# A default row read from the table by index, in place of a default copied into each gather buffer

## The chip, the cores and the metric

One core of one Trainium2 chip runs the whole program. The metric is device time in microseconds of one execution, the median of several runs.

## The reference, cut to what matters

A graph of N = 50,000 nodes with 256 features and E = 25,000 edges, sorted by destination, passes through two layers, each followed by a residual and a layer norm. The second layer, a graph convolution, is the one that the change touches:

```python
deg  = segment_sum(ew, col, N)              # edges weighted by w, and one self loop of weight 1 per node
dinv = rsqrt(deg)
x    = h @ Wc
out  = segment_sum(x[row] * (dinv[row] * ew * dinv[col])[:, None], col, N) + bc
y    = layernorm(h + out)
```

For a node without incoming edges deg is 1 and the sum holds the node's own row alone: out = h @ Wc + bc.

## The kernel before, in words

The kernel works in blocks of 512 rows (BLK), four tiles (TB) of 128. Edges are padded to EP = 25,088, which is 49 blocks (EB); nodes fill 98 blocks (NB), 392 tiles (NT). Every stage is a block of instruction streams, one for each engine, tied by semaphores, and a barrier stands between stages. Within a stage the order of each engine is written out by a helper (`pipeline`, `blocks`): at each turn it runs a list of steps, each with a lag in turns.

- Stage A computes the edge scores, stage S their softmax and the weights. S also fills the table `last_of`, one index for each node, with a default (`none_yet`, line 517, value BIG = 2^20).
- Stage B sums the first layer's messages along runs of edges with one destination. The sum is complete at a run's last edge, so a row is stored for each edge (`gat_tab`, EP rows of 260 numbers), and the index of the last edge is scattered into `last_of` at its destination (lines 776 to 779). A node that is nobody's destination keeps the default.
- Stage C goes over the nodes: it gathers each node's row of `gat_tab` by `last_of`, finishes layer 1 and stores `x1_tab`.
- Stage D goes over the edges for the second layer: GpSimd gathers source rows of `x1_tab` (`xr`, line 1302), ScalarE scales them, TensorE transposes them, VectorE sums along runs with a mask that says which neighbours share a destination (`mask_d`, line 1386, one 1 KB row sent to all 128 partitions), and SP stores the sums with 1/deg in column D into `gcn_tab` (`trow`, line 1392). 88 edges of the last tile are padding with source 0.
- Stage E goes over the nodes again. SP loads a block of `x1_tab` (`x1in`, line 1435). VectorE copies the block's indices (`lidx_e`, line 1526), GpSimd gathers rows of `gcn_tab` into `gin_e` with four indirect DMAs a block (line 1458). VectorE forms mix = x1in * gin_e[D] + gin_e[0:D] (line 1535), TensorE transposes it (1471), ScalarE evacuates the transpose (1502), TensorE multiplies by Wc and adds bc (1479, 1481), VectorE adds the residual and takes the statistics (1543 to 1565), ScalarE normalizes (1516) and SP stores (1442).

In stages C and E an index beyond the table moves no row: the gather's bounds check skips it. So the buffer must hold the default before the gather. In stage E that default is a row of zeros with a 1 in column D (`fill_e`, set by two GpSimd memsets, lines 1450 and 1452), and ScalarE copies it into a slot of `gin_e` (four slots, SL) after the four `mix` operations that read the slot (`refill`, line 1488: 128 x 1040 numbers a copy). GpSimd's gather waits for that copy (`e_fill`) and for the indices (`e_lidx`). `refill_used` runs in ScalarE's order one turn behind the evacuation, so behind the evacuation of the next tile.

Of the kernel before, what the change touches and what calls it, by code (L numbers as in the profile page):

```python
# [6 lines left out]
FP32 = mybir.dt.float32  # L7
# [4 lines left out]
ACT = mybir.ActivationFunctionType  # L12
AX = mybir.AxisListType

P = 128
N = 50000
E = 25000
D = 256
A = D // P
H = 8  # L20
TB = 4
# [49 lines left out]
def hold(eng, sem, count, gate):  # L71

    if not isinstance(count, int):
        eng.wait_ge(sem, count)
        eng.sem_inc(gate, 1)
    elif count > 0:
        eng.wait_ge(sem, count)


def build(nc, x, edge_index_cols, edge_dst_cols, edge_next_cols, dst_runs, edge_attr_t,  # L80
# [7 lines left out]
    last_of = nc.dram_tensor("last_of", (N, 1), I32).ap()  # L88
    gat_tab = nc.dram_tensor("gat_tab", (EP, ROW), FP32).ap()
    x1_tab = nc.dram_tensor("x1_tab", (N, ROW), FP32).ap()  # L90
    gcn_tab = nc.dram_tensor("gcn_tab", (EP, ROW), FP32).ap()

    ctx = ExitStack()
    with ctx:
        def sb(name, shape, dt=FP32, stack=ctx):
            return stack.enter_context(nc.sbuf_tensor(name, shape, dt))
# [3 lines left out]
        def sem(name):  # L100
            used.append(nc.alloc_semaphore(name))
            return used[-1]
# [330 lines left out]
        with s_ph as ph:  # L433
# [46 lines left out]
            with nc.Block() as block:  # L480
# [25 lines left out]
                @block.gpsimd  # L506
                def _(pool):
                    done = [0]

                    def link(ins):  # L510

                        done[0] += 1
                        ins.then_inc(s_pool, 1)
                        pool.wait_ge(s_pool, done[0])

                    nc.gpsimd.memset(s_self[:, :], 0.0).then_inc(s_zeroed, 1)
                    nc.gpsimd.memset(none_yet[:, :], BIG).then_inc(s_noedge, 1)
                    link(nc.gpsimd.memset(ones[:, :], 1.0))
                    link(nc.gpsimd.memset(mean_m[:, :], 1.0 / D))
                    pool.wait_ge(s_wts, 16 * len(w_loads))  # L520

                    for h in range(H):
                        wh = w_sb[:, :, h * D:(h + 1) * D]
                        bh = bias_bc[:, h * D:(h + 1) * D]
                        g = gate_bc[:, h:h + 1]
                        if h == 0:
                            link(nc.gpsimd.tensor_scalar(m1[:, :, 0:D], wh, g, None, ALU.mult))
                            link(nc.gpsimd.tensor_scalar(bgat[:, 0:D], bh, g, None, ALU.mult))
                        else:
                            link(nc.gpsimd.tensor_scalar(head_w[:, :, :], wh, g, None, ALU.mult))  # L530
                            link(nc.gpsimd.tensor_tensor(m1[:, :, 0:D], m1[:, :, 0:D], head_w[:, :, :], ALU.add))
                            link(nc.gpsimd.tensor_scalar(head_b[:, :], bh, g, None, ALU.mult))
                            link(nc.gpsimd.tensor_tensor(bgat[:, 0:D], bgat[:, 0:D], head_b[:, :], ALU.add))
                    for a in range(A):
                        link(nc.gpsimd.tensor_tensor(m1[:, a, a * P:(a + 1) * P], m1[:, a, a * P:(a + 1) * P],
                                                     ident[:, :], ALU.add))

                    pool.wait_ge(s_wot_sb, 1)
                    for a in range(A):
                        link(nc.gpsimd.tensor_scalar(wg[:, a, :], wot[:, a, :], gam[:, a:a + 1], None, ALU.mult))  # L540
                        link(nc.gpsimd.tensor_scalar(bet_bc[:, a, :], ones[:, :], bet[:, a:a + 1], None, ALU.mult))
                    pool.sem_inc(s_wg, 1)

                    link(nc.gpsimd.tensor_copy(bc_16[:, 0, :], bc_one[:, :]))
                    link(nc.gpsimd.tensor_tensor(bc_rest[:, :], bc_one[:, :], bc_16[:, 0, :], ALU.subtract))
                    link(nc.gpsimd.tensor_copy(bc_16[:, 1, :], bc_rest[:, :]))
                    link(nc.gpsimd.tensor_tensor(bc_rest[:, :], bc_rest[:, :], bc_16[:, 1, :], ALU.subtract))
                    nc.gpsimd.tensor_copy(bc_16[:, 2, :], bc_rest[:, :]).then_inc(s_bc, 1)

                    pool.wait_ge(s_mean_sb, 1)  # L550
                    for a in range(A):
                        link(nc.gpsimd.tensor_tensor(cwo[:, a, :], wg[:, a, :], means[:, 0, :], ALU.subtract))
                    link(nc.gpsimd.tensor_tensor(out_bias[:, :], bo_row[:, :], means[:, 1, :], ALU.add))
                    pool.wait_ge(s_hi, 1)
                    link(nc.gpsimd.tensor_tensor(w_lo[:, :, :], w_sb[:, :, :], w_hi[:, :, :].bitcast(FP32), ALU.subtract))
# [726 lines left out]
        d_fac = sem("d_fac")  # L1282
        d_pad = sem("d_pad")
        d_out = [sem(f"d_out{s}") for s in range(2)]
        d_mask = [sem(f"d_mask{s}") for s in range(SL)]
        with ExitStack() as ph:
            mask = sb("mask_d", [P, SL, BLK], BF16, stack=ph)
# [3 lines left out]
            scaled = sb("scaled", [P, 2, TB, D], stack=ph)  # L1291
            pfx = sb("pfx_d", [P, 2, A, BLK], stack=ph)
            trow = sb("trow", [P, 2, TB, ROW], stack=ph)

            with nc.Block() as block:
                @block.gpsimd
# [12 lines left out]
                def _(dve):  # L1309
# [22 lines left out]
                    def factor(b, s, q):  # L1332
                        wait_reuse(dve, d_out[s % 2], 16 * (2 * q + s // 2))
                        nc.vector.tensor_copy(trow[:, s % 2, :, D:D + 1], deg_inv[:, bass.ds(b * TB, TB)].unsqueeze(2)
                                              ).then_inc(d_fac, 1)
                    nc.vector.memset(trow[:, :, :, D:ROW], 0.0).then_inc(d_pad, 1)

                    nc.vector.memset(pfx[:, 1, :, BLK - 1:BLK], 0.0).then_inc(d_pad, 1)
                    dve.wait_ge(d_pad, 2)
# [42 lines left out]
                @block.sync  # L1382
                def _(sp):
                    def load_mask(b, s, q):
                        hold(sp, d_scan, b + 1 - SL, sp_gate)
                        sp.dma_start(mask[:, s, :], same_edges[bass.ds(b * BLK, BLK)].partition_broadcast(P)
                                     ).then_inc(d_mask[s], 16)

                    def store(b, s, q):
                        hold(sp, d_evac, b + 1, sp_gate)  # L1390
                        hold(sp, d_fac, b + 1, sp_gate)
                        sp.dma_start(gcn_tab[bass.ds(b * BLK, BLK), :].rearrange("(t p) c -> p t c", p=P),
                                     trow[:, s % 2, :, :]).then_inc(d_out[s % 2], 16)
                    pipeline(sp, EB, SL, SL, [(0, load_mask), (3, store)])
                    hold(sp, d_out[0], 16 * ((EB + 1) // 2), sp_gate)
                    hold(sp, d_out[1], 16 * (EB // 2), sp_gate)


        e_x = [sem(f"e_x{s}") for s in range(SL)]
        e_lidx = sem("e_lidx")  # L1400
        e_fill = sem("e_fill")
        e_tmpl = sem("e_tmpl")
        e_rows = [sem(f"e_rows{s}") for s in range(SL)]
        e_mix = sem("e_mix")
        e_rt = sem("e_rt")
# [10 lines left out]
        with ExitStack() as ph:  # L1416
            xin = sb("x1in", [P, SL, TB, D], stack=ph)
            lidx = sb("lidx_e", [P, SL, TB], I32, stack=ph)
            fill = sb("fill_e", [P, TB, ROW], stack=ph)
            gin = sb("gin_e", [P, SL, TB, ROW], stack=ph)  # L1420
            mix = sb("mix", [P, 4, D], stack=ph)
            rt = sb("rt_e", [P, 4, A, P], stack=ph)
# [7 lines left out]
            with nc.Block() as block:  # L1430
# [16 lines left out]
                @block.gpsimd  # L1447
                def _(pool):

                    nc.gpsimd.memset(fill[:, :, :], 0.0).then_inc(e_tmpl, 1)  # L1450
                    hold(pool, e_tmpl, 1, pool_gate)
                    nc.gpsimd.memset(fill[:, :, D:D + 1], 1.0).then_inc(e_tmpl, 1)

                    def gather(b, s, q, last):
                        hold(pool, e_fill, b + 1, pool_gate)
                        hold(pool, e_lidx, b + 1, pool_gate)
                        for t in range(TB):
                            nc.gpsimd.indirect_dma_start(  # L1458
                                out=gin[:, s, t, :], out_offset=None, in_=gcn_tab[:, :],
                                in_offset=bass.IndirectOffsetOnAxis(ap=lidx[:, s, t:t + 1], axis=0),  # L1460
                                bounds_check=EP - 1, oob_is_err=False).then_inc(e_rows[s], 16)

                    blocks(pool, SL, [(0, gather)])

# [19 lines left out]

                @block.scalar
                def _(act):
                    def refill(s):
                        nc.scalar.activation(gin[:, s, :, :], fill[:, :, :], ACT.Copy).then_inc(e_fill, 1)  # L1488

                    def refill_used(g, r, q):  # L1490
                        if r % TB == TB - 1:
                            act.wait_ge(e_mix, g + 1)
                            refill(r // TB)

                    act.wait_ge(e_tmpl, 2)
                    for s in range(SL):
                        refill(s)

                    def evacuate(g, r, q):
                        act.wait_ge(e_rt, g + 1)  # L1500
                        wait_reuse(act, e_o, g - 3)
# [9 lines left out]
                    def finish(g, r, q):  # L1511
                        s, t = r // TB, r % TB
                        if t == 0:
# [1 line left out]
                            wait_reuse(act, e_out[s], 16 * q)  # L1515
                        nc.scalar.activation(xo[:, s, t, :], y[:, s, t, :], ACT.Identity, bias=shift[:, s, t:t + 1],  # L1516
                                             scale=rstd[:, s, t:t + 1]).then_inc(e_fin, 1)
                    pipeline(act, NT, U, U, [(0, evacuate), (7, std), (1, refill_used), (13, finish)])

                @block.vector  # L1520
                def _(dve):
# [90 lines left out]
```

## Time and profile before

| | us |
|---|---|
| Median of 3 runs | 3500.2 |
| The runs | 3500.0, 3500.2, 3507.51 |
| The profiled execution | 3508.72 |
| Its span, first to last instruction | 3506.9 |
| Stage D, first gather to stage E's first instruction | 2647 to 2918 |
| Stage E | 2918 to 3507 |

Times within the trace are counted from the first instruction. Engines are PE (TensorE; PEld its weight loads), DVE (VectorE), ACT (ScalarE), POOL (GpSimd) and SP (SyncE). A row of a timeline gives start, duration, engine, line, operation, what it writes and reads, how often, and in brackets the idle time before it and what ended that. The DMA share is the mean busy share of the core's 16 DMA engines.

### The profile page before, as it was taken

The page shows a single profiled execution, that of the slowest core. Times are in us where ns is not written, and L with a number is a line of the kernel's source. Part 1 is how long each engine was busy: PE and PEld are TensorE (multiplying, and loading weights), DVE is VectorE, ACT ScalarE, POOL GpSimd, SP SyncE. Part 2 cuts the span into 40 slices and gives each one's busy share as a digit, 9 for nine tenths or more (in the row PEclk, how much of TensorE's full clock was granted, in tenths as well). Part 3 has the DMA queues.
Part 4 walks back from the last instruction along what each step waited for, and adds up shares of the span by engine and source line. Part 5 has one row for each costly group of instructions (what it writes and reads, how often), then busy time and mean ns, then how long its engine had stood idle before and what let it go on. Part 6 is the DMA issues. An engine that isn't in the chain of part 4 may idle for free. (4 is left out here: it accounts for less than half of the span.)

```text
span 3506.9 us, 68639 instructions
## 1 busy us (share of the span) xinstructions
PE 3075.1 (88%) x16716; PEld 2391.3 (68%) x16716; DVE 2575.8 (73%) x6371; ACT 1726.4 (49%) x3945; POOL 2209.8 (63%) x2174
## 2 busy tenths in 40 slices
PE   4888783499999999999987999999994557999998
PEld 1333331388888888888877999999994554666665
DVE  4332335768777777777777999999994556888887
ACT  1222222122222222222226999999994555777777
POOL 7777775634334433433437888888876776777774
PEclk8988886699999999999998999999996768999999
DMA  5444442011111111111114555555546886776776
GB/s 158 157 156 154 151 157 77 27 35 43 54 53 52 44 54 53 46 51 53 54 41 123 166 162 159 163 167 162 159 137 187 230 231 175 221 217 215 221 218 194
DMA packets 266414, 453.89 MB, mean 129 GB/s; under 512 B 57704, under 2 KB 182602, under 8 KB 265974
## 3 DMA queue, kind: packets, MB, share of 16 engines
q1 hardware_dynamic: 193934, 334.36, 29.2%
q0 software_dynamic: 72128, 118.90, 13.5%
q8 instruction: 20, 0.33, 0.0%
q14 instruction: 36, 0.29, 0.0%
q10 hardware_dynamic: 296, 0.00, 0.0%
HBM read 332.66 MB, written 183.59 MB: 147 GB/s over the span
## 5 line engine op out<-in xcount | busy, mean ns | idle before, releaser
L834 DVE SCALAR_TENSOR_TENSOR acc<-bank,beta_cols_sb,acc 128x256 f32<-128x256 f32 x1176 | 506.1, 477 | 265.9 <-PE bank L897 262.5
L895 PE MATMUL bank<-w_hi,hi 128*128 128x512 f32 x1568 | 614.9, 392 | 15.6 <-POOL lo L766 15.6
L896 PE MATMUL bank<-w_lo,hi 128*128 128x512 f32 x1568 | 610.9, 390 | 0.0
L897 PE MATMUL bank<-w_hi,lo 128*128 128x512 f32 x1568 | 610.8, 390 | 0.0
L1458 POOL DMA_INDIRECT gin_e<-gcn_tab,lidx_e x392 | 402.4, 1027 | 157.1 <-issue 136.1
L766 POOL TENSOR_TENSOR lo<-dt,hi 128x1024 fp32r<-128x1024 f32 x49 | 117.2, 2393 | 593.6 <-ACT hi L800 580.5
L807 ACT ACTIVATE acc<-bank,beta_cols_sb 128x256 f32<-128x256 f32 x392 | 164.8, 474 | 655.6 <-PE bank L897 641.6
L1063 POOL DMA_INDIRECT gin<-gat_tab,lidx x392 | 396.6, 1012 | 108.3 <-issue 101.4
L1479 PE MATMUL bank<-wc,rt_e 128*128 128x256 f32 x1568 | 404.3, 380 | 0.0
L895 PEld LDWEIGHTS bank<-w_hi,hi 128*128 128x128 f32 x1568 | 294.8, 188 | 75.4 <-issue 15.8
L897 PEld LDWEIGHTS bank<-w_hi,lo 128*128 128x128 f32 x1568 | 294.8, 188 | 61.4
L896 PEld LDWEIGHTS bank<-w_lo,hi 128*128 128x128 f32 x1568 | 295.0, 188 | 59.6
L316 DVE TENSOR_TENSOR df<-xs,xd 128x1024 f32<-128x1024 f32 x49 | 60.0, 1224 | 324.6 <-DMA xd<-in_x,idx 324.6
L1479 PEld LDWEIGHTS bank<-wc,rt_e 128*128 128x128 f32 x1568 | 267.9, 191 | 20.5
L1104 PE MATMUL bank<-m_hi,xt_hi 128*128 128x258 f32 x784 | 259.0, 330 | 3.0 <-DVE res L1219 3.0
L1126 PE MATMUL bank<-cwo_hi,rt_hi 128*128 128x256 f32 x784 | 253.5, 323 | 1.0 <-DVE y L1241 1.0
L776 POOL DMA_INDIRECT last_of<-note x196 | 194.1, 990 | 88.3 <-issue 46.7
L1186 ACT ACTIVATE xo<-y,shift,rstd 128x256 f32<-128x256 f32 x392 | 231.2, 593 | 31.4 <-DVE shift L1265 31.3
L230 POOL DMA_INDIRECT xd<-in_x,idx x196 | 207.4, 1058 | 59.7 <-issue 59.4
L230 POOL DMA_INDIRECT xs<-in_x,idx x196 | 201.5, 1028 | 68.5 <-issue 58.2
L1302 POOL DMA_INDIRECT xr<-x_tab,idx_d x196 | 195.8, 999 | 72.5 <-issue 56.1
L1071 POOL TENSOR_TENSOR xb<-xin,out_bias 128x1024 f32<-128x1024 f32 x98 | 235.8, 2406 | 2.1
(228 smaller groups left out, 8022.8 us busy)
## 6 DMA issues: line engine op xcount, KB each, us to landing
x_tab<-xo SPq DMA_DIRECT2D x98, 520.0 KB, 4.6
xin<-in_x SPq DMA_DIRECT2D x98, 512.0 KB
x1in<-x_tab SPq DMA_DIRECT2D x98, 512.0 KB
out_x<-xo_e SPq DMA_DIRECT2D x98, 512.0 KB, 2.8
gat_tab<-grow SPq DMA_DIRECT2D x49, 520.0 KB, 3.7
gcn_tab<-trow SPq DMA_DIRECT2D x49, 520.0 KB
diff_t<-d_t SPq DMA_DIRECT2D x49, 512.0 KB, 3.2
dt<-diff_t SPq DMA_DIRECT2D x49, 512.0 KB, 4.1
```

The source lines that it names most:

```text
L230: nc.gpsimd.indirect_dma_start(out=rows[:, s, t, :], out_offset=None, in_=x[:, :], in_offset=bass.IndirectOffsetOnAxis(ap=idx[:, s, c:c + ...
L834: nc.vector.scalar_tensor_tensor(acc[:, t % 2, h, :], bank[n][:, h * D:(h + 1) * D], beta_cols_sb[:, 2 * n + h, bass.ds(u, 1)], acc[:, t % ...
L895: nc.tensor.matmul(bank[n][:, :], hi[:, s, a, e], w_hi[:, a, w], start=a == 0, stop=False)
L896: nc.tensor.matmul(bank[n][:, :], hi[:, s, a, e], w_lo[:, a, w], start=False, stop=False)
L897: last = nc.tensor.matmul(bank[n][:, :], lo[:, s, a, e], w_hi[:, a, w], start=False, stop=a == A - 1)
L1063: nc.gpsimd.indirect_dma_start(out=gin[:, s, t, :], out_offset=None, in_=gat_tab[:, :], in_offset=bass.IndirectOffsetOnAxis(ap=lidx[:, s, ...
L1071: nc.gpsimd.tensor_tensor(xb[:, s, :, :], xin[:, s, :, :], out_bias[:, :].unsqueeze(1).to_broadcast([P, TB, D]), ALU.add).then_inc(c_xb, 1)
L1104: nc.tensor.matmul(to, xt_hi[:, r % XT, a, :], m1_hi[:, a, :], start=a == 0, stop=False)
L1126: nc.tensor.matmul(to, rt_hi[:, r % RT, a, :], cwo_hi[:, a, :], start=a == 0, stop=False)
L1186: nc.scalar.activation(xo[:, s, t, 0:D], y[:, s, t, :], ACT.Identity, bias=shift[:, s, t:t + 1], scale=rstd2[:, s, t:t + 1]).then_inc(c_fi ...
L1458: nc.gpsimd.indirect_dma_start(out=gin[:, s, t, :], out_offset=None, in_=gcn_tab[:, :], in_offset=bass.IndirectOffsetOnAxis(ap=lidx[:, s, ...
L1479: nc.tensor.matmul(bank[2 + r % 4][:, 0:D], rt[:, r % 4, a, :], wc[:, a, :], start=a == 0, stop=False)
```

## The change

The table `gcn_tab` gets one row more, row EP, which holds zeros and a 1 in column D. `last_of` is filled with EP in place of BIG. In stage E the bounds check lets EP pass, so a node without edges gathers row EP like any other row. ScalarE's copies, the template `fill_e` and its semaphores go; GpSimd's gather waits for the `mix` operations that read the slot before. The default row is built by VectorE at the start of stage D (`no_edge`, two memsets with a wait between them) and stored by SP ahead of the stage's first mask loads. In stage C the bound stays EP - 1.

```diff
-    gcn_tab = nc.dram_tensor("gcn_tab", (EP, ROW), FP32).ap()
+    gcn_tab = nc.dram_tensor("gcn_tab", (EP + 1, ROW), FP32).ap()
...
-                    nc.gpsimd.memset(none_yet[:, :], BIG).then_inc(s_noedge, 1)
+                    nc.gpsimd.memset(none_yet[:, :], EP).then_inc(s_noedge, 1)
...
+            no_edge = sb("no_edge", [1, ROW], stack=ph)
...
                     nc.vector.memset(trow[:, :, :, D:ROW], 0.0).then_inc(d_pad, 1)
+                    nc.vector.memset(no_edge[:, :], 0.0).then_inc(d_none, 1)
+                    dve.wait_ge(d_none, 1)
+                    nc.vector.memset(no_edge[:, D:D + 1], 1.0).then_inc(d_none, 1)
...
+                    hold(sp, d_none, 2, sp_gate)
+                    sp.dma_start(gcn_tab[EP:EP + 1, :], no_edge[:, :]).then_inc(d_none_out, 16)
                     pipeline(sp, EB, SL, SL, [(0, load_mask), (3, store)])
+                    hold(sp, d_none_out, 16, sp_gate)
...
-            fill = sb("fill_e", [P, TB, ROW], stack=ph)
...
-                    nc.gpsimd.memset(fill[:, :, :], 0.0).then_inc(e_tmpl, 1)
-                    hold(pool, e_tmpl, 1, pool_gate)
-                    nc.gpsimd.memset(fill[:, :, D:D + 1], 1.0).then_inc(e_tmpl, 1)
-
                     def gather(b, s, q, last):
-                        hold(pool, e_fill, b + 1, pool_gate)
+                        hold(pool, e_mix, TB * (b + 1 - SL), pool_gate)
                         hold(pool, e_lidx, b + 1, pool_gate)
...
-                                bounds_check=EP - 1, oob_is_err=False).then_inc(e_rows[s], 16)
+                                bounds_check=EP, oob_is_err=False).then_inc(e_rows[s], 16)
...
-                    def refill(s):
-                        nc.scalar.activation(gin[:, s, :, :], fill[:, :, :], ACT.Copy).then_inc(e_fill, 1)
-
-                    def refill_used(g, r, q):
-                        if r % TB == TB - 1:
-                            act.wait_ge(e_mix, g + 1)
-                            refill(r // TB)
-
-                    act.wait_ge(e_tmpl, 2)
-                    for s in range(SL):
-                        refill(s)
-
...
-                    pipeline(act, NT, U, U, [(0, evacuate), (7, std), (1, refill_used), (13, finish)])
+                    pipeline(act, NT, U, U, [(0, evacuate), (7, std), (13, finish)])
```

## Rows read from the trace of the kernel before

**Rows 1.** The page, chain that ended last: shares of the span by line.

```profile
PE bank L1479 10%; PE bank L1471 4%; PE bank L1481 2%; POOL gin_e L1458 0%; DMA gin_e<-gcn_tab,lidx_e 0%; ACT xo_e L1516 0%; ACT gin_e L1488 0%; POOL fill_e L1450 0%; DVE st_e L1547 0%; DVE mix L1535 0%; ACTq L1430 0%; DVE y_e L1543 0%; POOLq L1458 0%; ACT rstd_e L1509 0%; DVE mv_e L1553 0%
```

**Rows 2.** Windows: stretch, length; PE, PEld, DVE, ACT, POOL busy; clock, DMA, GB/s.

```profile
2750.00:2800.00 50.00, 27.40 (x149) 24.45 (x150) 28.95 (x50) 26.91 (x60) 38.25 (x39) 0.70 0.90 230
...
2935.00:3480.00 545.00, 545.00 (x2643) 355.22 (x2641) 483.32 (x1791) 422.31 (x935) 392.12 (x382) 1.00 0.71 215
```

**Rows 3.** Waits from 2912 us on: who waited for whom, total, times, longest.

```profile
POOL gin_e L1458 <- ACT gin_e L1488: 21.0, 26, 1.9
...
DVE mix L1535 <- DMA gin_e<-gcn_tab,lidx_e: 12.9, 3, 8.6
```

**Rows 4.** Timeline of the start of stage E, merged.

```profile
2918.59 0.97 POOL L1450 MEMSET fill_e<- 128x1040 f32 x1 [16.17 <-POOLq L1295]
2918.62 0.97 DVE L1526 COPY lidx_e<-last_sb 128x4 int32<-128x4 int32 x3 [6.02 <-PEq L1295]
...
2919.75 3.95 ACT L1488 ACTIVATE gin_e<-fill_e 128x1040 f32<-128x1040 f32 x4 [4.73 <-POOL fill_e L1452]
2921.63 1.01 POOL L1458 DMA_INDIRECT gin_e<-gcn_tab,lidx_e  x1 [1.92 <-ACT gin_e L1488]
...
2930.76 1.00 POOL L1458 DMA_INDIRECT gin_e<-gcn_tab,lidx_e  x1 [0.30 <-issue]
...
2933.86 0.48 DVE L1535 SCALAR_TENSOR_TENSOR mix<-x1in,gin_e 128x256 f32<-128x256 f32 x1 [3.94 <-DMA gin_e<-gcn_tab,lidx_e]
```

**Rows 5.** Groups by line, from 2560 us on: count, busy us, mean ns, idle before.

```profile
L1458 POOL DMA_INDIRECT gin_e<-gcn_tab,lidx_e x392 | 402.4, 1027 | 157.1 <-issue 136.1 <-ACT gin_e L1488 21.0
...
L1302 POOL DMA_INDIRECT xr<-x_tab,idx_d x196 | 195.8, 999 | 72.5 <-issue 56.1 <-DVE idx_d L1312 13.4 <-ACT scaled L1348 3.0
...
L1488 ACT ACTIVATE gin_e<-fill_e 128x1040 f32<-128x1040 f32 x102 | 108.0, 1062 | 4.7 <-POOL fill_e L1452 4.7
```

**Rows 6.** Timeline of the start of stage D, merged.

```profile
2645.62 1.76 SPq L1386 DMA_DIRECT2D mask_d<-same_row  x4
2645.70 0.09 DVE L1336 MEMSET trow<- 128x32 f32 x1 [6.99 <-PEq L1023]
...
2645.85 0.38 DVE L1312 COPY idx_d<-idx_cols 128x4 int32<-128x4 int32 x4
2647.14 1.04 POOL L1302 DMA_INDIRECT xr<-x_tab,idx_d  x1 [13.10 <-DVE idx_d L1312]
...
2659.34 2.44 DVE L1327 TENSOR_TENSOR_SCAN pfx_d<-mask_d,pfx_d,bank 128x512 f32<-128x512 bf16 x2
```

**Rows 7.** Issue to landing of three tiles: stage C's gather, stage D's gather, stage D's masks.

```profile
DMA to landing us min/median/max: 2.5/3.6/5.3
...
DMA to landing us min/median/max: 2.8/4.4/5.7
...
DMA to landing us min/median/max: 3.4/4.8/6.6
```

**Rows 8.** Timeline in the middle of stage E: one block's load, last gather, first use.

```profile
3209.62 0.57 SPq L1435 DMA_DIRECT2D x1in<-x_tab  x1
...
3212.74 1.00 POOL L1458 DMA_INDIRECT gin_e<-gcn_tab,lidx_e  x1 [0.31 <-issue]
...
3221.64 0.49 DVE L1535 SCALAR_TENSOR_TENSOR mix<-x1in,gin_e 128x256 f32<-128x256 f32 x1
```

**Rows 9.** The chain that ended last, in order of time: start, length, what.

```profile
2930.76 3.07 DMA gin_e<-gcn_tab,lidx_e
```

**Rows 10.** The page's DMA lines: 40 slices in GB/s, a queue, an issue with landing.

```profile
GB/s 158 157 156 154 151 157 77 27 35 43 54 53 52 44 54 53 46 51 53 54 41 123 166 162 159 163 167 162 159 137 187 230 231 175 221 217 215 221 218 194
...
q0 software_dynamic: 72128, 118.90, 13.5%
...
out_x<-xo_e SPq DMA_DIRECT2D x98, 512.0 KB, 2.8
```

**Rows 11.** Timeline of the end of stage D: the last gather and its first use.

```profile
2901.41 1.00 POOL L1302 DMA_INDIRECT xr<-x_tab,idx_d  x1 [0.30 <-issue]
...
2905.21 0.17 DVE L1318 TENSOR_TENSOR coef<-beta_cols_sb,xr 128x4 f32<-128x4 f32 x1 [2.82 <-DMA xr<-x_tab,idx_d]
```

More of the change, by code:

```diff
@@ L1284, in build @@
         d_out = [sem(f"d_out{s}") for s in range(2)]
+        d_none = sem("d_none")
+        d_none_out = sem("d_none_out")
         d_mask = [sem(f"d_mask{s}") for s in range(SL)]
@@ L1400, in build @@
         e_lidx = sem("e_lidx")
-        e_fill = sem("e_fill")
-        e_tmpl = sem("e_tmpl")
         e_rows = [sem(f"e_rows{s}") for s in range(SL)]
```

## The prediction

> **What bounds the kernel now.** I first read the page's chain of the work that ended last [rows 1]: TensorE's lines 1479, 1471 and 1481 hold 10%, 4% and 2% of the span, and every other line is rounded to 0%. These three are the matmuls of the last stage, E. So whatever this change is worth is decided in stage E, from about 2918 us on.
>
> Second, the windows [rows 2]. From 2935 to 3480 us TensorE is busy for 545.00 of 545.00 us at the full granted clock, while ScalarE is busy for 422.31 (77%), VectorE for 483.32 and GpSimd for 392.12. The 2643 matmuls of that window are seven to a tile of 128 nodes, so a tile takes 545 / (2643 / 7) = 1.44 us, a block of four tiles 5.78 us, and 392 tiles take 566 us.
>
> Third, the list of waits in stage E [rows 3]. Those that bear on the gathers are small: GpSimd waited 21.0 us in all for ScalarE's refill of `gin_e`, in 26 of 392 gathers, and VectorE waited 12.9 us in three waits for a gather to land. The last long one of these, 3.94 us, ends at 2933.86 with the rows of block 1 [rows 4]; behind it, in 566 us, no gather holds anybody up. Stage E is thus a short start, set by gathers, and then a pure TensorE stretch.
>
> **Removed.** ScalarE loses 102 copies of 1062 ns, 108.0 us in all [rows 5]. 98 of them lie beside a TensorE that never pauses, so they are worth nothing on the path; the cover is TensorE's 5.78 us a block against ScalarE's 77%. The four at the start, with two GpSimd memsets, are on the path. GpSimd starts at 2918.59 with 0.97 us of memset, ScalarE copies from 2919.75, and the first gather is issued at 2921.63, 0.82 us after that first copy ends at about 2920.8 [rows 4]. Without them the first gather needs only the first `lidx_e`. Three of these copies took 0.97 us from 2918.62, in the time of GpSimd's memset, where four index copies of stage D, with GpSimd idle, took 0.38 us [rows 4, 6]. So the index is ready at about 2918.8 if the memset held VectorE up, and at 2919.6 if it did not. From there to the issue it is 0.8 us by the row just read, or 1.1 to 1.3 us by the start of stage D (index copies from 2645.85, first gather 2647.14). The first gather then goes out between 2919.6 and 2920.9: 0.7 to 2.0 us sooner. I take 1.8, nearer to the end at which the memset did it. The gathers behind it follow every 1.30 us as before.
>
> In the steady part the gather of a block waited for a refill that came after ScalarE's work on the next tile; the new wait, for the four `mix` operations of the block four earlier, ends sooner. Behind the waiting GpSimd instruction only further gathers are queued, so this wait can only loosen something.
>
> **Added: rows that move.** Until now a node without an edge had an index beyond the table, and its row did not move. The 25,000 drawn destinations hold 19,686 different nodes, so 30,314 of 50,000 nodes now read 1040 bytes more: 31.5 MB, all from row EP. In stage C the bound on the index is still EP - 1, so EP is skipped there as before, at no cost. GpSimd pays nothing for a row that moves: in stage D, where all of the drawn edges' rows move, a gather takes 999 ns, in stage E 1027 [rows 5]. Four issues are 4 x 1.30 = 5.2 us against TensorE's 5.78.
>
> What may grow is the time from issue to landing. No landing is printed for stage E; the nearest rows are those of stage C, where 39% of the rows move (2.5 / 3.6 / 5.3 us, least, median and most), and of stage D (2.8 / 4.4 / 5.7) [rows 7]. In the steady part there is room: the last gather of a block is issued at 3212.74 and its rows are first read at 3221.64, 8.9 us later [rows 8], so even 5.7 us leaves 3.2. The node rows (`x1in`) are loaded at 3209.62 for that same use, 12 us later [rows 8]; the longest landing of these rows, a mask's 6.6 us [rows 7], is little more than half of that.
>
> At the start there is no room. The stretch without pause begins when block 1's gather has landed, 3.07 us after its last issue at 2930.76 in the chain [rows 4, 9]. By stage D's landings this becomes 2.8 to 5.7 us, so between 0.3 us less and 2.6 us more; I take 0.8 us more, the step from the median of stage C to that of D. Blocks behind block 1 gain 5.78 - 5.2 = 0.57 us each on TensorE, so a late one among them costs less than block 1 would.
>
> **Added in stage D.** VectorE gets two memsets of one partition and a wait between them, ahead of the first index copies that GpSimd's first gather waits for. The memset that is there takes 0.09 us [rows 6], so the pair and the hop cost about 0.25 us on the path; the bounds are 0.1 and 0.8 (a wait as long as the 0.8 us above). SP waits for them and issues one DMA of 1040 bytes ahead of the mask loads: some 0.25 us and one issue of 0.44 us (four took 1.76) [rows 6]. The masks are first read at 2659.34, 13.7 us after the first was issued, and land in at most 6.6 us [rows 6, 7]: hidden. At the end of the stage the new wait on that DMA ended long before.
>
> **The sum.** 1.8 sooner, 0.8 and 0.25 later: 0.75 us less than the profiled execution's 3508.7 us (span 3506.9), so 3508.0. That execution is 8.5 us above the median of the runs, 3500.2, with one run at 3507.51 near it. On the median I forecast 3499.4. The unknown costs bound it at 2.0 + 0.3 - 0.1 = 2.2 us faster (3498.0) and 2.6 + 0.8 - 0.7 = 2.7 us slower (3502.9). With the runs' own scatter of 7.5 us the case's own range is 3496 to 3510. A measurement of this kernel can tell about 0.2%, 7 us, from no change.
>
> **Rival 1: the DMA engines become the bound of stage E (slower).** The place is the 16 DMA engines, which carry per block 512 KB of node rows in, 512 KB out, and now 520 KB of gathered rows instead of some 205. Stage E moves 215 GB/s at a share of 0.71 [rows 2]; 31.5 MB in 566 us add 56, so 271 to 273 GB/s. It decides when the share would pass 1. By stage E's own ratio the limit is 215 / 0.71 = 303 GB/s: it fits, at 0.90. By the software queue's row (13.5% of the span for 118.90 MB [rows 10], 4.0 us of every engine a MB) the gathers add 125 us in 566, 0.22, and the share becomes 0.93. By stage D, where every gathered row moves, it is 230 GB/s at 0.90, so a limit of 256: it does not fit, and stage E becomes 273 / 256 = 1.07 times as long, 38 us more: 3538. For it speaks that D's mix of gathers is the nearest; against it, that in D the gathers' issue sets the pace (195.8 us busy and 72.5 idle for 196 of them, 1.37 us each [rows 5], or 268 us of the stage), so its rate need not be a limit. Two of three rows say that it fits. I give it 14%.
>
> The Trainium skill puts the limit elsewhere (DMA: Bandwidth & Descriptors, section "Where 436 GB/s comes from": for transfers between HBM and SBUF the HBM side binds, at about 358 GB/s a core). By that page 273 fits and the sum stays; by stage D's row it is 38 us more. No stage of this trace comes near 358, the highest slice being 231 [rows 10].
>
> **Rival 2: one row is read too often (slower).** Of a block's 512 rows 310 are now one and the same. They take longer than TensorE's block if one read of that row costs more than 5.78 us / 310 = 18.6 ns. The nearest rows are the mask loads, which read the same 1 KB 128 times: they land in 4.8 us at the median [rows 7]. Less the 2.8 us that the store of a block takes in all [rows 10], that is 2.0 us or 16 ns a read: just inside, at 4.9 us a block. With nothing taken off it would be 37 ns, 11.6 us a block, and 98 x 5.8 = 570 us more; at 20 ns it would be 6.2 us a block and 41 us more: 3540. Against it: the last tile of stage D has 88 padding edges that all read row 0, and its gather, issued at 2901.41, was used at 2905.21, 3.8 us later and under the median of 4.4 [rows 7, 11]. I give it 8%.
>
> **Rival 3: faster by more than 0.2%.** That would need 7 us. All that TensorE still loses to gathers in stage E is the wait up to 2933.86, and the sooner first issue reaches 2.0 us of it. ScalarE's freed 108 us help only if TensorE or VectorE waited for it, and the largest wait on its refills, GpSimd's 21.0 us, ends in no TensorE pause behind 2935 [rows 2, 3]. 3%, at about 3491, by luck of the runs as much as by the change.
>
> **That the change does less than it says** would show as no rise of the software queue's bytes: the time would then be 3499, inside the forecast.
>
> **How the numbers follow.** Forecast 75%, rival 1 14%, rival 2 8%, rival 3 3%. So faster 0.03, same 0.75, slower 0.22. The range 3495 to 3525 holds the first case whole and the mild part of rivals 1 and 2, and leaves out some 3% below and 14% above.
>
> **What would show it.** ScalarE's 102 copies gone and its share in the steady windows falling from 77% to about 59%; the software queue's bytes up from 118.90 to about 150.4 MB; the DMA share in the steady windows at 0.90 to 0.95; TensorE still busy for all of 2935 to 3480; the first gather of stage E 0.7 to 2.0 us nearer to the stage's start. The forecast is wrong if VectorE's `mix` waits for gathers past the first three blocks (then rival 1 with a DMA share near 1, or rival 2 with a lower one), or if TensorE pauses in the steady windows.

## The result and the profile after

The changed kernel takes 3574.41 us (median, 3570.36 to 3579.51) against 3503.86 us before on the same chip (3500.0 to 3508.79): a ratio of 1.0201, 95% interval 1.018 to 1.0223. It is slower, by 71 us, and lies outside the predicted range. The profiled execution took 3579.51 us.

The page of the kernel after, chain that ended last by engine and by line, and its DMA lines (40 slices in tenths of busy share; queues with packets, MB and share of the span; an issue with its median landing):

```profile
DMA  5544441011111111111134455555549889999997
...
q1 hardware_dynamic: 193936, 334.36, 28.7%
q0 software_dynamic: 72128, 150.43, 19.3%
...
PE 12%; DMA 6%; DVE 0%; issue 0%; ACT 0%; DVEq 0%; SPq 0%; POOL 0%; ACTq 0%; POOLq 0%
PE bank L1481 7%; DMA x1in<-x_tab 6%; PE bank L1473 3%; PE bank L1483 2%; DVE mix L1525 0%; DMA gin_e<-gcn_tab,lidx_e 0%; DVE y_e L1533 0%; ACT xo_e L1506 0%; DVE st_e L1537 0%; POOL gin_e L1460 0%; SPq L1441 0%; ACT rstd_e L1499 0%; DVEq L68 0%; ACTq L1436 0%; DVE mv_e L1543 0%
...
x1in<-x_tab SPq DMA_DIRECT2D x98, 512.0 KB, 11.5
```

The chain was TensorE alone [rows 1]. The DMA engines are at nine tenths in most slices of stage E, and 6% of the span in the chain is now a load of node rows (`x1in`), which the change doesn't touch. The windows show the same stretches as [rows 2]:

```profile
2935.00:3480.00 545.00, 513.74 (x2373) 332.61 (x2373) 429.77 (x1603) 305.48 (x751) 343.56 (x341) 0.95 0.97 240
2750.00:2800.00 50.00, 30.53 (x160) 27.24 (x160) 25.96 (x48) 24.39 (x55) 38.17 (x39) 0.66 0.89 229
```

Stage D is as before. In stage E TensorE runs 2373 matmuls in the 545 us in place of 2643. A block now takes 545 / (2373 / 28) = 6.43 us, where it took 5.78: 0.65 us more, times 98 blocks 64 us. Stage E as a whole went from 588 us to 660 (2918.0 to 3577.7). The DMA engines are full, 0.97, and yet move only 240 GB/s. Of the 545 us TensorE pauses for 31; the 270 matmuls missing are worth 270 x 545 / 2643 = 56 us, and the other 24 us are slower matmuls: the granted clock averages 0.95 where it was 1.00.

Who waited for whom from 2912 us on (total, times, longest):

```profile
POOL gin_e L1460 <- DVE lidx_e L1516: 144.4, 70, 19.0
DVE mix L1525 <- DMA x1in<-x_tab: 63.7, 25, 7.5
PE bank L1473 <- DVE mix L1525: 57.5, 18, 17.9
...
DVE mix L1525 <- DMA gin_e<-gcn_tab,lidx_e: 15.6, 2, 12.5
```

Against [rows 3], the wait for gathers is still two long ones at the start; the new one is `mix` waiting for `x1in`, 63.7 us in 25 waits. The chain in order of time (start, length, what) has twelve of them, one each 45 to 67 us, the first two and the longest being

```profile
2922.93 7.86 DMA gin_e<-gcn_tab,lidx_e
...
2969.51 16.74 DMA x1in<-x_tab
...
3015.27 16.03 DMA x1in<-x_tab
...
3469.58 19.40 DMA x1in<-x_tab
```

A load of node rows had 12 us until its use [rows 8]; now its median landing is 11.5 us and its longest 19.4. The DMA view of 2935 to 3480 us splits the engines' time by queue. Columns of a queue: packets, MB, share of 16 engines; of an issue: count, KB each, median landing. Of the kernel before:

```profile
q1 hardware_dynamic: 62736, 97.01, 51.6%
q0 software_dynamic: 18337, 20.18, 19.2%
...
x1in<-x_tab SPq DMA_DIRECT2D x94, 512.0 KB
...
gin_e<-gcn_tab,lidx_e POOLq DMA_INDIRECT x382
```

And of the kernel after:

```profile
q0 software_dynamic: 16291, 45.20, 50.9%
q1 hardware_dynamic: 55268, 85.50, 45.8%
...
x1in<-x_tab SPq DMA_DIRECT2D x84, 512.0 KB, 12.0
...
gin_e<-gcn_tab,lidx_e POOLq DMA_INDIRECT x341
```

This view shows most. Per block the loads and stores (q1) hold all 16 engines for 0.516 x 545 / 94 = 2.99 us before and 0.458 x 545 / 84 = 2.97 us after: their price is unchanged. A block's four gathers (q0) held them for 0.192 x 545 / (382 / 4) = 1.10 us and now for 0.509 x 545 / (341 / 4) = 3.25 us. The sum was 4.09 us of TensorE's 5.78; it is 6.22 us now, more than TensorE needs, and the DMA engines set the pace.

At the start of stage E (compare [rows 4]):

```profile
2918.05 0.31 DVE L1516 COPY lidx_e<-last_sb 128x4 int32<-128x4 int32 x3 [6.87 <-PEq L1298]
2919.03 1.00 POOL L1460 DMA_INDIRECT gin_e<-gcn_tab,lidx_e  x1 [18.99 <-DVE lidx_e L1516]
...
2922.93 0.99 POOL L1460 DMA_INDIRECT gin_e<-gcn_tab,lidx_e  x1 [0.30 <-issue]
...
2930.81 0.49 DVE L1525 SCALAR_TENSOR_TENSOR mix<-x1in,gin_e 128x256 f32<-128x256 f32 x1 [12.45 <-DMA gin_e<-gcn_tab,lidx_e]
...
2935.67 0.48 DVE L1525 SCALAR_TENSOR_TENSOR mix<-x1in,gin_e 128x256 f32<-128x256 f32 x1 [3.11 <-DMA gin_e<-gcn_tab,lidx_e]
```

The first gather goes out 1.0 us after the stage's start, 2.0 us sooner than before, but block 0's rows are used 7.9 us after its last issue, and block 1's first use comes 17.7 us into the stage (15.3 before).

### The profile page after: what moved, and what is told of

It is laid out like the page before. It is cut to its first block and busy times, and to the rows that moved or that the text cites. A ratio compares the mean times of both kernels' runs of the same rounds, so it can differ in the third digit from the quotient of the medians.

```text
span 3577.7 us, 68626 instructions
## 1 busy us (share of the span) xinstructions
PE 3099.4 (87%) x16716; PEld 2409.3 (67%) x16716; DVE 2570.6 (72%) x6373; ACT 1638.4 (46%) x3843; POOL 2199.7 (61%) x2172
## 3 DMA queue, kind: packets, MB, share of 16 engines
q0 software_dynamic: 72128, 150.43, 19.3%
## 5 line engine op out<-in xcount | busy, mean ns | idle before, releaser
L1460 POOL DMA_INDIRECT gin_e<-gcn_tab,lidx_e x392 | 395.6, 1009 | 248.8 <-DVE lidx_e L1516 144.4
L1481 PE MATMUL bank<-wc,rt_e 128*128 128x256 f32 x1568 | 424.4, 395 | 0.0
L1481 PEld LDWEIGHTS bank<-wc,rt_e 128*128 128x128 f32 x1568 | 281.4, 200 | 23.7
L1492 ACT ACTIVATE rt_e<-bank 128x256 f32<-128x256 f32 x392 | 150.5, 384 | 298.1 <-PE bank L1473 294.1
L1525 DVE SCALAR_TENSOR_TENSOR mix<-x1in,gin_e 128x256 f32<-128x256 f32 x392 | 183.5, 468 | 90.2 <-DMA x1in<-x_tab 63.7
## 6 DMA issues: line engine op xcount, KB each, us to landing
x1in<-x_tab SPq DMA_DIRECT2D x98, 512.0 KB, 11.5
```

The lines of the kernel that those rows point to most:

```text
L1460: nc.gpsimd.indirect_dma_start(out=gin[:, s, t, :], out_offset=None, in_=gcn_tab[:, :], in_offset=bass.IndirectOffsetOnAxis(ap=lidx[:, s, ...
L1481: nc.tensor.matmul(bank[2 + r % 4][:, 0:D], rt[:, r % 4, a, :], wc[:, a, :], start=a == 0, stop=False)
```

## The experiments

Three theories stood after the result. **One row**: 30,314 of 50,000 gathered rows, 310 of a block's 512, are now one and the same row of the table, and it is its repetition that costs. **Bytes**: 31.5 MB more fill the DMA engines, whichever rows they come from. **Waits**: the new order (no refill, the gather tied to `mix`) lets transfers collide. Ratios are to the kernel before in the same series of runs.

### Without the refills, and the default row not moved

The kernel after, with the bound at EP - 1 in stage E, so that no default row moves; the four first fills stay.

```diff
-                                bounds_check=EP, oob_is_err=False).then_inc(e_rows[s], 16)
+                                bounds_check=EP - 1, oob_is_err=False).then_inc(e_rows[s], 16)
```

> The changed kernel with the bound of stage E's gather back at EP - 1, so that no default row moves, and with the four first copies of the default into the gather buffers kept; the 98 later copies stay out. Nodes without edges therefore take whatever row their slot held before: their part of the output is left stale. It is the change without its traffic. Theory of the traffic (bytes or one row): ratio to the kernel before 0.998 to 1.001, DMA share in stage E 0.71. Theory of the waits (gathers that go out sooner collide with the loads): slower, 1.01 to 1.02.

Measured: 3506.06 us, ratio 0.9999 (0.9986 to 1.0012). The same window:

```profile
2935.00:3480.00 545.00, 545.00 (x2643) 355.28 (x2643) 482.28 (x1790) 341.60 (x839) 384.84 (x382) 1.00 0.69 216
```

ScalarE has lost its 98 later refills (422.31 us of the window before, 341.60 now) and TensorE is as busy as ever. To within 0.13%, the refills were worth nothing and the new wait costs nothing.

### The default row moved, the refills kept

The kernel before, with the row EP, the default EP and the bound EP; every copy and wait stays.

```diff
-                    nc.gpsimd.memset(none_yet[:, :], BIG).then_inc(s_noedge, 1)
+                    nc.gpsimd.memset(none_yet[:, :], EP).then_inc(s_noedge, 1)
...
-                                bounds_check=EP - 1, oob_is_err=False).then_inc(e_rows[s], 16)
+                                bounds_check=EP, oob_is_err=False).then_inc(e_rows[s], 16)
```

> The kernel before, with all of ScalarE's copies and its waits, but with the table's row EP, the default index EP and the bound EP: the traffic of the change alone. Theory of the traffic: ratio 1.015 to 1.023, DMA share in stage E 0.95 to 0.98, waits of mix for x1in. Theory of the waits: 0.999 to 1.003.

Measured: 3569.68 us, 1.0189 (1.0166 to 1.0212).

```profile
2935.00:3480.00 545.00, 507.93 (x2355) 328.90 (x2354) 425.74 (x1595) 378.41 (x836) 343.44 (x340) 0.95 0.96 242
```

The loss is all here, with the same signs: share 0.96 at 242 GB/s, and `mix` waiting 68.7 us for `x1in`. The waits theory falls. It is the traffic.

### The same bytes from 625 rows

The kernel after, with 640 copies of the default row in the table; node n takes copy n mod 625.

```diff
-                    nc.gpsimd.memset(none_yet[:, :], EP).then_inc(s_noedge, 1)
+                    nc.gpsimd.iota(none_yet[:, :], pattern=[[1, N // 80]], base=EP, channel_multiplier=0).then_inc(s_noedge, 1)
```

> The changed kernel with 640 default rows in the table in place of one; node n takes row EP + n mod 625, so as many bytes move, but a block's nodes read different rows. Theory of the bytes (the engines are full whatever row is read): ratio 1.015 to 1.023, DMA share 0.95 to 0.98. Theory of the one row (reads of the same row hinder each other): 0.997 to 1.002, DMA share 0.88 to 0.93, the software queue's share well under the 19.3% of the changed kernel.

Measured: 3507.48 us, 1.0005 (0.9994 to 1.0015). The window, and from the DMA view of the same stretch the software queue:

```profile
2935.00:3480.00 545.00, 545.00 (x2644) 355.29 (x2644) 482.32 (x1791) 344.13 (x846) 378.85 (x374) 1.00 0.89 271
```

```profile
q0 software_dynamic: 18000, 49.94, 37.2%
...
gin_e<-gcn_tab,lidx_e POOLq DMA_INDIRECT x374
```

The same 150.43 MB in the software queue, more bytes in a second than the kernel after (271 GB/s against 240), a lower share, and no loss. A block's gathers hold the engines for 0.372 x 545 / 93.5 = 2.17 us, in place of 3.25. The bytes theory falls; the one row stands. The loads land in 4.9 us at the median.

### Half of the nodes on the default row

The kernel of the second experiment, every second node keeping BIG.

```diff
-                    nc.gpsimd.memset(none_yet[:, :], EP).then_inc(s_noedge, 1)
+                    nc.gpsimd.memset(none_yet[:, 0::2], EP).then_inc(s_noedge, 1)
+                    nc.gpsimd.memset(none_yet[:, 1::2], BIG).then_inc(s_noedge, 1)
```

> The traffic of the change at half its size: as rows_with_refill, but only nodes with an even index have the default EP, the others keep the index beyond the table and the copied default. Stage E's DMA share is 0.71 before and 0.97 after at a longer stage. Theory of the bytes: share 0.85 to 0.92 and ratio 0.999 to 1.003, since the engines are not full. Theory of the one row: half as many reads of that row hinder each other; ratio 0.999 to 1.006.

Measured: 3506.04 us, 1.0002 (0.999 to 1.0014), DMA share 0.82. With half of the reads no time is lost, so the loss does not grow in proportion to them.

### Two rows, adjacent and far apart, and eight

The kernel after, with two default rows next to each other, which the nodes take in turn; the same with 512 rows (532 KB) between them; and with eight adjacent ones.

```diff
-                    nc.gpsimd.memset(none_yet[:, :], EP).then_inc(s_noedge, 1)
+                    nc.gpsimd.memset(none_yet[:, 0::2], EP + 0).then_inc(s_noedge, 1)
+                    nc.gpsimd.memset(none_yet[:, 1::2], EP + 1).then_inc(s_noedge, 1)
```

> The changed kernel with two default rows that lie next to each other: nodes with an even index take row EP, the others row EP + 1. Theory that the reads of one row wait for each other: a block of stage E takes about 6.4 us in the changed kernel for 310 such reads, 21 ns a read; with 155 reads a row it is 3.2 us, under TensorE's 5.78, so the ratio to before is 0.998 to 1.004 and the DMA share 0.89 to 0.93. Theory that it is the place and not the row (two rows, 1040 bytes apart, hinder each other as one does): 1.012 to 1.021, share over 0.95.

> As rows_2, but the two default rows lie 512 rows (532 KB) apart. Theory of the one row: as rows_2, 0.998 to 1.004. Theory of the place: better than rows_2, 0.998 to 1.004 where rows_2 stays over 1.012.

> The changed kernel with eight default rows next to each other, node n takes row EP + n mod 8 of its group. Theory of the one row: 39 reads a row and block, 0.8 us; 0.998 to 1.003, DMA share 0.88 to 0.91. Theory of the place: the eight rows span 8 KB, so between rows_2 and the 625 rows: 1.000 to 1.015.

| | us | ratio (95%) | DMA share, GB/s | landing of `x1in`, median, most |
|---|---|---|---|---|
| two, adjacent | 3508.95 | 1.0011 (1.0 to 1.0022) | 0.91, 270 | 5.5, 6.6 |
| two, 532 KB apart | 3506.75 | 1.0011 (0.9999 to 1.0022) | 0.91, 271 | 5.4, 6.6 |
| eight, adjacent | 3506.23 | 1.001 (0.9998 to 1.0021) | 0.89, 272 | 5.1, 5.9 |

One second row, 1040 bytes further, takes nearly the whole loss away. Distance adds nothing that can be seen, and eight rows are like 625.

### One row in stage D

Reads of one row in a stage without refills and node loads, though its mask loads and stores stay beside them: the kernel before, with all indices of stage D's gathers set to 0.

```diff
-                        nc.vector.tensor_copy(idx[:, s, :], idx_cols[:, bass.ds(b, 1), 0:TB].rearrange("p o c -> p (o c)")
-                                              ).then_inc(d_idx, 1)
+                        nc.vector.memset(idx[:, s, :], 0).then_inc(d_idx, 1)
```

> The kernel before, with the indices of stage D's gather set to 0, so that each of the 512 gathered rows of a block is row 0 of x1_tab; the second layer's messages are wrong by that, everything else is as before. It measures the price of a read of one row by itself, in a stage that GpSimd's issue paces at 5.2 us a block. Theory that such reads wait for each other at 21 ns: 512 x 21 = 10.7 us a block, 49 x 5.5 = 270 us more, ratio 1.07 to 1.08. Theory that they only make the DMA engines busier (6.9 in place of 4.0 us of every engine for a MB, by the software queue's share after and before): 26 MB x 2.9 = 76 us more engine time on a stage of 258 us at a share of 0.85, some 37 us more, ratio 1.005 to 1.015.

Measured: 3662.15 us, 1.0454 (1.0428 to 1.0479). The tile of the gathered rows (count, ns, first and last start; then least, median and longest landing), and a window of the stage:

```profile
L1302 POOL DMA_INDIRECT xr<-x_tab,idx_d x196: 992/998/1039, 2637.7 to 3033.8; - x196
...
DMA to landing us min/median/max: 4.0/11.9/21.5
```

```profile
2700.00:2950.00 250.00, 92.78 (x464) 78.31 (x464) 79.37 (x145) 78.32 (x174) 115.68 (x116) 0.60 0.97 139
```

The 196 gathers run over 396.1 us, where they ran over 254.3 (2647.14 to 2901.41 [rows 6, 11]): 396.1 / 48.75 = 8.1 us a block in place of 5.2. The bytes are the same, the engines are at 0.97, and they move 139 GB/s, where [rows 2] show 230. The ratio lies between the two expectations and meets neither. The DMA view of the window, and that of the kernel before from 2700 to 2900 us:

```profile
q0 software_dynamic: 5565, 15.45, 72.7%
q1 hardware_dynamic: 19579, 19.33, 24.1%
...
xr<-x_tab,idx_d POOLq DMA_INDIRECT x116, 12.2
```

```profile
q1 hardware_dynamic: 25806, 25.50, 47.1%
q0 software_dynamic: 7371, 20.43, 41.6%
...
xr<-x_tab,idx_d POOLq DMA_INDIRECT x154, 4.5
```

A block's 512 reads of the one row hold all 16 engines for 0.727 x 250 / (116 / 4) = 6.27 us, 12.2 ns a read. The 512 reads of drawn rows before hold them for 0.416 x 200 / (154 / 4) = 2.16 us. Masks and stores add 0.241 x 250 / 29 = 2.08 us, and 6.27 + 2.08 = 8.35 us is about the 8.1 us that a block takes. So the 8.1 us, 16 ns a read, are not the pace of the row by itself: they hold the stage's other transfers too.

### Half of the node load taken away

The kernel after, `x1in` loaded with 128 of 256 columns from the fifth block on.

```diff
-                        sp.dma_start(xin[:, s, :, :], node_rows(x1_tab, b, D, last)).then_inc(e_x[s], 16)
+                        w = D if isinstance(b, int) and b < SL else D // 2
+                        sp.dma_start(xin[:, s, :, 0:w], node_rows(x1_tab, b, w, last)).then_inc(e_x[s], 16)
```

> The changed kernel, with its one default row, but from the fifth block of stage E on SP loads only columns 0 to 127 of a block of x1_tab (256 KB in place of 512); columns 128 to 255 of the residual input stay those of an earlier block, so that half of the output is wrong. As many reads of the one row, fewer other bytes. In the stage with nothing but such reads for a gather they cost 8.2 us for 512, 16 ns a read; 310 of them are 5.0 us a block, under TensorE's 5.78. Theory that the reads hold the DMA engines, which then lack for the loads: with the loads halved the engines suffice; ratio to before 0.998 to 1.006, DMA share 0.80 to 0.95, no wait of mix for x1in. Theory that the reads of the row alone set the pace of stage E (21 ns each in the changed kernel): ratio still 1.012 to 1.022, with mix waiting for gin_e.

Measured: 3529.29 us, 1.0063 (1.0042 to 1.0084): two thirds of the loss gone, between the two theories. `mix` still waits for `x1in` (25.5 us in 16 waits, 63.7 in 25 before the halving), and not for the gathers behind the stage's start. The DMA view of the stretch:

```profile
q0 software_dynamic: 17615, 48.86, 56.7%
q1 hardware_dynamic: 60287, 69.79, 38.5%
...
x1in<-x_tab SPq DMA_DIRECT2D x91, 256.0 KB, 8.8
gin_e<-gcn_tab,lidx_e POOLq DMA_INDIRECT x368
```

Gathers 0.567 x 545 / 92 = 3.36 us a block, loads and stores 0.385 x 545 / 91 = 2.31: together 5.67 us, just under TensorE's 5.78. Halving the load's bytes took 0.66 us off, and with 2% to spare the loads are still late at times.

### Three quarters of the nodes on the default row

The kernel of the second experiment, every fourth node keeping BIG.

```diff
                     nc.gpsimd.memset(none_yet[:, :], EP).then_inc(s_noedge, 1)
+                    nc.gpsimd.memset(none_yet[:, 3::4], BIG).then_inc(s_noedge, 1)
```

> As the kernel with half of the traffic, but three of four nodes have the default EP: some 233 reads of the one row in a block. Half of the traffic gave a DMA share of 0.82 and no loss, all of it 0.97 and 1.02. Theory that the engines fill up: share 0.88 to 0.95 and ratio 0.999 to 1.005. A loss in proportion to the reads would give 1.010 to 1.015.

Measured: 3509.73 us, 1.0008 (0.9997 to 1.0019), share 0.90 at 256 GB/s, TensorE without a pause. So none, half, three quarters and all of the nodes give ratios of 1, 1.0002, 1.0008 and 1.0189 at shares of 0.71, 0.82, 0.90 and 0.96: no loss that stands out of the noise until the engines are full.

### Nearly no node load

As above, with 8 columns loaded in place of 128.

> As half_load, but from the fifth block of stage E on only 8 of 256 columns of x1_tab are loaded (16 KB a block), so the residual input is stale but for these. What is left in stage E beside the 310 reads of the one row a block are the other gathered rows and the stores. half_load lost 0.6% where the changed kernel lost 2%. Theory that the reads hold the engines against the loads: 0.998 to 1.003, DMA share under 0.9. Theory that the reads of the row set a pace of their own, near 19 to 21 ns in this stage: 1.004 to 1.02 with mix waiting for gin_e.

Measured: 3505.56 us, 1.0016 (1.0004 to 1.0028). TensorE is busy for all of 2935 to 3480 at the full clock, share 0.84. The DMA view of the stretch:

```profile
q0 software_dynamic: 18018, 49.97, 56.2%
q1 hardware_dynamic: 62464, 50.09, 27.5%
...
gin_e<-gcn_tab,lidx_e POOLq DMA_INDIRECT x374
```

With the load gone the gathers still hold the engines for 0.562 x 545 / 93.5 = 3.28 us a block (3.25 in the kernel after). So this is the price of reading one row, and no effect of the loads beside it. With the stores alone beside them, the reads of the one row fit into TensorE's block. What makes up the 0.16% that is left was not traced.

### Two rows in turn in stage D

```diff
-                        nc.vector.memset(idx[:, s, :], 0).then_inc(d_idx, 1)
+                        nc.vector.memset(idx[:, s, 0::2], 0)
+                        nc.vector.memset(idx[:, s, 1::2], 1).then_inc(d_idx, 1)
```

> As d_one_row (stage D's gathers read one row, ratio 1.045, 8.2 us a block or 16 ns a read), but the gathers alternate between rows 0 and 1 of x1_tab, so that each row is read 256 times a block; the second layer's messages are wrong by that. If reads wait only for reads of the same row, 256 x 16 = 4.1 us is under the 5.2 us of GpSimd's issue where two gathers are under way at once: 1.000 to 1.015. If rows 1040 bytes apart hinder each other as one row does: 1.04 to 1.05.

Measured: 3542.88 us, 1.0127 (1.011 to 1.0144).

```profile
L1302 POOL DMA_INDIRECT xr<-x_tab,idx_d x196: 992/998/1042, 2635.7 to 2922.7; - x196
...
DMA to landing us min/median/max: 3.6/8.4/11.4
```

287.0 / 48.75 = 5.9 us a block: 8.1 with one row, 5.9 with two, 5.2 with the drawn ones. By the DMA view of 2700 to 2900 us, where the software queue has 64.0% in 129 gathers, a block's reads hold the engines for 0.640 x 200 / (129 / 4) = 3.97 us, against 6.27 with one row and 2.16 with the drawn ones. The ratio lies in the range of the first theory, but not by its working: with 16 ns for reads of the same row alone a block would have kept its 5.2 us. Two rows take much of the price away here too, but not all; each is still read 256 times a block.

## Why the prediction was wrong

**The step that failed** is the steady part of stage E, which the sum put at nothing. The prediction held a landing of at most 5.7 us against 8.9 us of room for the gathered rows, and one of at most 6.6 us against 12 us for the node rows, both landings read in other stages. Under the change the node rows land after 11.5 us at the median and 19.4 at most, and `mix` waits for them.

The reason was there, divided between two rivals. Rival 2 saw one row read too often, "just inside, at 4.9 us a block", and gave it 8%; it held that price against TensorE's 5.78 us as if the row had the DMA engines to itself. Rival 1 added the gathers' bytes to what the engines carry, but at the price of rows that differ. The two meet in one resource: reads that come back to one row keep their engine longer, and the engines are what the node loads need. In sum, for a block:

| | gathers, us of all 16 engines | loads and stores | sum | ratio |
|---|---|---|---|---|
| before | 1.10 | 2.99 | 4.09 | 1 |
| 310 reads, 625 rows | 2.17 | 3.01 | 5.18 | 1.0005 |
| 310 reads, two adjacent rows | 2.35 | 2.90 | 5.25 | 1.0011 |
| 155 reads, one row | 1.77 | 3.02 | 4.79 | 1.0002 |
| 233 reads, one row | 2.24 | 2.97 | 5.21 | 1.0008 |
| 310 reads, one row | 3.25 | 2.97 | 6.22 | 1.0201 |
| the same, half of the load | 3.36 | 2.31 | 5.67 | 1.0063 |
| the same, nearly no load | 3.28 | 1.61 | 4.89 | 1.0016 |
| TensorE's block | | | 5.78 | |

The kernel is slower by 2% where this sum passes TensorE's block, by 0.6% where it comes within 2% of it, and by at most about 0.2% elsewhere. The added term was mis-sized: by the software queue's 4.0 us a MB the prediction had 125 / 98 = 1.28 us a block more for the gathers; it is 1.07 with many rows and 2.15 with one. Rival 2's 16 ns a read, from the masks, was mis-sized the other way: the 310 reads add 2.15 us of all engines to a block, 6.9 ns each, and the 512 of stage D hold them 12.2 ns each. That a block of stage D comes to 16 ns a read in all is chance, since its masks and stores are in it. The row's reads alone do not pass TensorE's block; the sum with the other transfers does.

**The evidence that misled** is the last gather of stage D, whose 88 padding edges all read row 0 and landed in under the median time [rows 11]. It is one gather at the end of a stage. The delay at the start of stage E (7.9 us from issue to use) and the slow blocks of stage D appear where hundreds of such reads follow each other. The masks' rows [rows 7], which gave a repeated read a price at all, pointed the right way.

**The other steps.**
- ScalarE's copies off the path: right, shown by the first experiment (0.9999). Its share of the window is 56%, near the forecast 59%, but by two errors that offset each other in part: with every block passing it is 341.60 / 545 = 63% (first experiment), and after the change a tenth fewer blocks pass.
- GpSimd pays nothing for moving rows: right, 1009 ns a gather (1027 before). The software queue carries 150.43 MB, as forecast.
- The first gather 1.8 us sooner: 2.0, the end at which GpSimd's memset had held up VectorE's copies (three now take 0.31 us, 0.97 before).
- Its landing 0.8 us later: wrong. Block 0's landing in the chain is 7.86 us, and block 1's first use comes 2.4 us later in the stage. With 625 rows block 0's landing in the chain is 5.16 us, at the upper end of the forecast's 2.8 to 5.7.
- Stage D's start 0.25 us later: the first index copy now follows the first memset by 0.53 us, 0.15 before [rows 6], so 0.38.
- DMA share 0.90 to 0.95 with TensorE never pausing: with two rows in turn the share is 0.91 and with 625 it is 0.89, both without a pause; with one row neither holds. The sum of the prediction is that of another kernel, in which the defaults differ.
- The signs named ahead: TensorE pauses, as named, but `mix` waits for `x1in` and not for gathers. A DMA share near 1 was to mean rival 1 and a lower one rival 2; it came with the cause of rival 2.
- Rival 1's limit of 256 GB/s by stage D: refuted by 271 GB/s without a loss.

The Trainium skill (DMA: Bandwidth & Descriptors, section "Where 436 GB/s comes from") puts the limit for transfers between HBM and SBUF at about 358 GB/s a core. No run here reached it: the most in the windows of stage E from 2935 to 3480 us was 272. The engines were full at 240 GB/s with one row in stage E, and at 139 with one row in stage D.

**What stays open.** The runs show that reads of one row hold the DMA engines, and that the price of a read grows with how often it is read: by the same view a default row adds 16 x 2.15 us / 310 = 111 ns of one engine with all nodes on one row, 78 ns with three quarters of them, 69 ns with half, and 55 ns with 625 rows. Where on the way to the memory the reads queue was not measured. Why the landings of the loads, once late, are late in groups, some 45 to 67 us apart, was not tried.

No version here beats the kernel before: those with two, eight or 625 rows lie at 1.0005 to 1.0011, since the ScalarE time that they free bounds nothing.

## What to carry to other kernels

When a skipped or masked access is turned into a read of a shared default, count how many reads fall on the same row; two or more copies of it, taken in turn, cost a few bytes and removed nearly all of the price here. For two costs that lie beside each other, add what each takes of the resource that they share (here each queue's share of the DMA engines for a block) before comparing with the bound; each for itself fitted. A busy share near 1 does not say whether the bytes are many or the packets slow. Here the same bytes from other rows told: 271 GB/s at a share of 0.89, where one row gave 240 at 0.97.

## What the runs showed of the hardware that was not expected

- In stage D, 512 reads of one row of 1040 bytes in HBM (the memory that the tables lie in) hold all 16 DMA engines for 6.27 us, reads of two rows in turn for 3.97 us and reads of drawn rows for 2.16 us; with one row the engines show as busy 0.97 of the time at 139 GB/s.
- In stage E the loads and stores beside such reads keep their price (2.97 us of all engines a block, 2.99 before) and only land later: the loads after 11.5 us at the median, 19.4 at most, with 12 us until their use.
- Short pauses of TensorE cost nearly twice their length: 31 us of pauses in 545 us came with 24 us of slower matmuls. The windows below stand around two pauses (1.71 and 2.06 us, the last ending at 3183.84). The mean granted clock is 1.00 up to them, 0.72 in the window behind them and 1.00 again in the next. Within the slow stretch four matmuls of line 1481 take 1.91 us (from 3185.63) where they took 1.03 at 3184.11 and at 3190.03: the lower of the two levels, 1.2 in place of 2.4 GHz.

```profile
3178.00:3184.00 6.00, 3.94 (x20) 2.39 (x19) 2.90 (x11) 2.65 (x7) 3.62 (x4) 1.00 0.96 257
3184.00:3190.00 6.00, 6.00 (x23) 3.87 (x23) 4.88 (x20) 2.80 (x7) 3.55 (x4) 0.72 0.95 242
3190.00:3196.00 6.00, 6.00 (x31) 3.99 (x30) 4.71 (x19) 3.67 (x9) 3.82 (x5) 1.00 0.90 254
```
